# Last pair of expert blocks summed in token order on chip

## The chip, the cores and the metric

The kernel runs on one core of a Trainium2 chip. The metric is the device time of one execution in microseconds (us). The kernel before takes 390.69 us, the median of three runs (390.32 to 391.01).

## What is computed

The reference is a small vision transformer tower over 128 images: a tokenizer (convolution, local and global attention), one attention layer with a LayerNorm, and a mixture of eight experts with a LayerNorm. Five tokens of 256 channels come out per image, 640 tokens in all, held as five tiles of 128. Only the end matters here:

```python
gate_scores = softmax(x @ Wg + bg)
h = relu(einsum('btc,ech->bteh', x, W1) + b1)            # 8 experts, C=256, H=1024
expert_out = einsum('bteh,ehc->btec', h, W2) + b2
topk_scores, topk_idx = top_k(gate_scores, 2)
out = sum(expert_out[topk_idx] * softmax(topk_scores))
h = layernorm(h + out)
```

## The kernel before

The program is written per engine, with hand-set semaphores; each engine works through its list in order. Matrix products are made of three passes with a high and a low part of each operand (`_hi`, `_lo`, type float32r).

Expert 6 (`DENSE`) runs over all 640 tokens. The other experts run over **blocks** of 256 rows: VectorE ranks the tokens (`find_rows`), POOL scatters each token's row to its place in the DRAM scratch `x_rows` by ten indirect DMAs (line 1298), and each block is loaded back, turned and multiplied. The number of blocks depends on the data; here there are six. A hardware loop runs the first `2*loops` blocks (four), and the last two, u=0 and u=1, are written out behind it.

In a block, chunk j of the hidden layer (eight chunks) goes: TensorE `block_hidden` (line 1067) into a PSUM bank, ScalarE relu into `h_f` (711), VectorE copy to `h_hi` (1848) and subtraction to `h_lo` (1850), TensorE `block_outer` two chunks later (1081). Beside this run the weights of the next block: ScalarE makes `w_hi` (721), POOL the even pieces of `w_lo` (`split_low`, 1291), VectorE the odd ones (1833). VectorE's piece j waits for POOL's piece j-1, and its list behind that waits too.

At a block's end ScalarE copies the result to `y_block` (737) and SP stores it to `y_rows`. The expert bias, weighted by the gates, is a plain fp32 product of `gates_t` and `b2_wide` (1089), made at three places of the last pair and added to `acc` by VectorE (1890). When all six blocks are stored, POOL fetches both rows of every token from `y_rows`, one indirect DMA per tile and choice, ten in all (1315). For each tile VectorE adds two gated rows (1943), takes LayerNorm statistics (1946, 1948), POOL raises the variance to the power -1/2 (1186), VectorE normalises (1958), and SP stores the tile (557).

## Time and profile before

| | |
|---|---|
| median of three runs | 390.69 us |
| the profiled execution | 390.63 us |
| its span, first to last instruction | 388.8 us |
| TensorE busy | 344.7 us (89%) |
| VectorE, ScalarE, POOL busy | 267.7, 180.9, 156.8 us |
| mean granted TensorE clock | 0.966 of full speed |

The span is 1.83 us shorter than that execution's own time. Busy shares are averages over stages with different limits: the page shows TensorE above nine tenths in nearly every fortieth of the span but the last three, so the end of the program has to be read by itself, from the timeline and from the chain of work that ended last.

### The profile page before, as it was taken

How to read it: one execution, taken by the hardware profiler on the slowest of the kernel's cores; microseconds unless marked ns; L12 is line 12 of the kernel's file. 1: busy time of each engine (PE TensorE's matmuls, PEld its weight loads, DVE VectorE, ACT ScalarE, POOL GpSimd, SP SyncE). 2: the span in 40 equal slices, each digit the busy share in tenths (PEclk: the TensorE clock that was granted, in tenths of full speed). 3: DMA queues.
4: the chain of work that ended last, by engine and by line, in shares of the span. 5: the costliest groups of instructions: out<-in, count | busy, mean ns of one | idle time of the engine just before them, and what ended most of it. 6: DMA issues, size and time to landing. Idle time of an engine off the chain costs nothing.

```text
span 388.8 us, 6854 instructions
## 1 busy us (share of the span) xinstructions
PE 344.7 (89%) x2274; PEld 303.8 (78%) x2274; DVE 267.7 (69%) x590; ACT 180.9 (47%) x462; POOL 156.8 (40%) x180
## 2 busy tenths in 40 slices
PE   8999999999799989998987999899999999999400
PEld 8898989987798968886556658799989999989400
DVE  1832255877388564967797689786689999977245
ACT  1655565555356555464563230333346776764100
POOL 3442363555464464435102101527614444432173
PEclk9999999999899999999999999989999999999955
DMA  7970054198960000150030003002373665740033
GB/s 269 413 186 3 0 189 182 35 327 245 364 205 0 2 1 3 27 191 2 0 108 1 3 0 108 2 4 83 108 244 110 187 213 162 249 137 29 27 100 102
DMA packets 31158, 44.89 MB, mean 115 GB/s; under 512 B 3884, under 2 KB 25880, under 8 KB 31128
## 3 DMA queue, kind: packets, MB, share of 16 engines
q1 hardware_dynamic: 30168, 41.88, 32.5%
q0 software_dynamic: 960, 2.62, 2.2%
q8 instruction: 17, 0.28, 0.3%
q14 instruction: 13, 0.11, 0.1%
HBM read 34.02 MB, written 10.49 MB: 114 GB/s over the span
## 4 chain that ended last, share of the span: by engine, by line
PE 40%; issue 21%; DVE 19%; POOL 15%; ACT 3%; DMA 1%; POOLq 0%; DVEq 0%; ACTq 0%
PE psum L914 14%; PE psum L831 14%; POOL w_lo L1291 7%; PE psum L815 4%; PE psum L867 3%; POOL x_rows L1298 3%; POOL att_prod L1315 2%; PE psum L781 2%; POOL rs L1186 1%; DVE att_prod L438 1%; DVE patch_lo L1376 1%; ACT kv L625 1%; PE psum L886 1%; DMA att_prod<-y_rows,row_from 1%; DVE prod L1455 1%
## 5 line engine op out<-in xcount | busy, mean ns | idle before, releaser
L1376 DVE TENSOR_TENSOR patch_lo<-psum,patch_hi 126x384 fp32r<-126x384 f32 x72 | 31.9, 484 | 57.1 <-ACT patch_hi L588 57.1
L831 PE MATMUL psum<-conv_hi,patch_hi 126*128 126x258 f32 x180 | 54.5, 303 | 0.0
L1291 POOL TENSOR_TENSOR w_lo<-w_raw,w_hi 128x512 fp32r<-128x512 f32 x23 | 32.6, 1417 | 49.1 <-ACT w_hi L721 49.1
L1196 POOL TENSOR_TENSOR redsum<-redsum,cen 128x258 f32<-128x258 f32 x32 | 25.1, 785 | 67.3 <-ACT cen L598 67.3
L831 PE MATMUL psum<-conv_hi,patch_lo 126*128 126x258 f32 x180 | 51.5, 286 | 0.0
L831 PE MATMUL psum<-conv_lo,patch_hi 126*128 126x258 f32 x180 | 51.3, 285 | 0.0
L711 ACT ACTIVATE h_f<-psum,cols 128x256 f32<-128x256 f32 x48 | 22.8, 475 | 28.4 <-PE psum L1067 21.6
L831 PEld LDWEIGHTS psum<-conv_hi,patch_hi 126*128 126x128 f32 x180 | 34.6, 192 | 0.1
L831 PEld LDWEIGHTS psum<-conv_lo,patch_hi 126*128 126x128 f32 x180 | 34.7, 193 | 0.0
L831 PEld LDWEIGHTS psum<-conv_hi,patch_lo 126*128 126x128 f32 x180 | 34.5, 192 | 0.0
L625 ACT ACTIVATE kv<-psum 128x512 f32<-128x512 f32 x36 | 21.5, 598 | 23.1 <-PE psum L914 23.1
L598 ACT ACTIVATE cen<-psum 128x258 f32<-128x258 f32 x36 | 14.0, 389 | 38.9 <-PE psum L831 38.9
L1850 DVE TENSOR_TENSOR h_lo<-h_f,h_hi 128x256 fp32r<-128x256 f32 x48 | 30.5, 635 | 1.7
L721 ACT ACTIVATE w_hi<-w_raw 128x512 fp32r<-128x512 f32 x48 | 29.9, 623 | 0.9 <-DMA w_raw<-in_L_ffn_W_dram 0.9
L1081 PE MATMUL psum<-w_hi,h_hi 128*128 128x256 f32 x96 | 28.2, 293 | 1.8 <-DVE h_lo L1850 1.4
L1208 POOL TENSOR_SCALAR patches<-lines 128x588 f32<-128x588 f32 x36 | 26.4, 735 | 6.6 <-DMA lines<-in_x_dram 6.6
L914 PE MATMUL psum<-wkv_hi,turn_hi 128*128 128x512 f32 x72 | 28.5, 396 | 0.5 <-DVE turn_lo L1383 0.5
L588 ACT ACTIVATE patch_hi<-psum 126x384 fp32r<-126x384 f32 x72 | 27.5, 436 | 2.4 <-PE psum L815 2.4
L914 PE MATMUL psum<-wkv_hi,turn_lo 128*128 128x512 f32 x72 | 28.3, 394 | 0.0
L914 PE MATMUL psum<-wkv_lo,turn_hi 128*128 128x512 f32 x72 | 28.3, 393 | 0.0
L1067 PE MATMUL psum<-xb_hi,w_hi 128*128 128x256 f32 x96 | 27.9, 290 | 0.0
L815 PE MATMUL psum<-ident,patches 128*126 128x128 f32 x180 | 26.2, 277 | 1.7 <-POOL patches L1208 1.7
(287 smaller groups left out, 973.0 us busy)
## 6 DMA issues: line engine op xcount, KB each, us to landing
w_raw<-in_L_ffn_W_dram SPq DMA_DIRECT2D x14, 1024.0 KB, 5.3
lines<-in_x_dram SPq DMA_DIRECT2D x6, 1764.0 KB, 9.2
x_rows<-zeros SPq DMA_DIRECT2D x1, 3712.0 KB, 17.7
y_rows<-zeros SPq DMA_DIRECT2D x1, 3072.0 KB, 22.7
x_block<-x_rows SPq DMA_DIRECT2D x6, 256.0 KB, 4.3
y_rows<-y_block SPq DMA_DIRECT2D x6, 256.0 KB, 5.8
out_dram<-h SPq DMA_DIRECT2D x5, 128.0 KB, 1.8
conv_raw<-in_L_tok_conv_w_dram SPq DMA_DIRECT2D x1, 588.0 KB, 3.9
```

The source lines that it names most:

```text
L588: nc.scalar.activation(patch_hi[0:K, t % 2, a:b, :], psum[0:K, PATCH_BANK[(2 * t + g) % 3], 0:(b - a) * P], ACT.Copy).then_inc(patch_hi_do ...
L625: nc.scalar.activation(kv[:, v % 2, n, :], src, ACT.Copy).then_inc(result_copied, 1)
L721: nc.scalar.activation(hi(u), raw, ACT.Copy).then_inc(w_hi_done, 1)
L815: last = nc.tensor.transpose(psum[0:K, bank, (k - a) * P:(k - a + 1) * P], patches[:, t % 3, START[k] * PS:START[k] * PS + K], ident[:])
L831: last = nc.tensor.matmul(dst, p, w, start=(m == 0), stop=(m == len(passes) - 1))
L914: last = nc.tensor.matmul(psum[:, bank, 0:width], p, m_w, start=(m == 0 and kind != "qkv"), stop=(m == len(passes) - 1))
L1067: last = nc.tensor.matmul(psum[:, j % 4, 0:BLOCK], w, xt, start=(m == 0), stop=(m == len(passes) - 1))
L1081: last = nc.tensor.matmul(psum[:, EXPERT_BANK + u, a * C:(a + 1) * C], chunk(h, j)[:, cut], w[w_u][:, j, :], start=(j == 0 and m == 0 and ...
L1208: nc.gpsimd.tensor_scalar(patches[:, t % 3, :].rearrange("p (l x) -> p l x", x=PS), lines[:, r, :, col:col + PS], 1.0, 0.0, ALU.mult, ALU. ...
L1291: nc.gpsimd.tensor_tensor(lo(u), raw, hi(u).bitcast(F32), ALU.subtract).then_inc(pool_lo_done, 1)
L1376: V.tensor_tensor(patch_lo[0:K, t % 2, a:b, :], psum[0:K, PATCH_BANK[(2 * t + g) % 3], 0:(b - a) * P].rearrange("p (k t) -> p k t", t=P), ...
L1850: V.tensor_tensor(chunk(h_lo, j), chunk(h_f, j), chunk(h_hi, j).bitcast(F32), ALU.subtract).then_inc(h_split, 1)
```

## The change

The four looped blocks go through DRAM as before. The last two don't: their outputs are scaled by the gate, split in high and low parts, and multiplied on TensorE by 0/1 matrices that bring the rows into token order, straight into one PSUM bank per tile. For that each scattered row carries four more numbers (token number, two gates, the place of its first choice), so rows of `x_rows` are 260 wide instead of 256.

Per tile, a bank receives the bias product (`second_bias`), the four half blocks (`add_last`, a high and a low product each) and, for tiles 2 to 4, `acc` by a product with the identity (`add_acc`, plain fp32). For tiles 0 and 1 VectorE adds `acc`. `acc` itself gets the fetched rows of the earlier blocks (`add_fetched`) while the last block runs. POOL's ten fetches move up: they now wait for the looped blocks' stores alone. In the last block ScalarE writes `h_hi` as a second relu, in place of VectorE's copy. The last block's two halves lie in different banks and finish one after the other (`last_outers`). The last normalisation of tiles 0 to 2 goes to ScalarE (`finish_tile`).

The core of the diff ("..." marks what is left out):

```diff
-        x_rows = nc.dram_tensor("x_rows", [SPARE + TOK, C], F32, kind="Internal").ap()
+        x_rows = nc.dram_tensor("x_rows", [SPARE + TOK, C + TAGS], F32, kind="Internal").ap()
...
 @block.sync
-            store_outputs(2 * loops, 0)
-            store_outputs(2 * loops + 1, 1)
...
 @block.scalar
+            def last_high(b, u):
+                act.wait_ge(row_gates_made, 1)
+                for a in range(2):
+                    if u == 0:
+                        act.wait_ge(hidden_used, J * (b + 2))
+                    else:
+                        act.wait_ge(last_half_done, a + 1)
+                    nc.scalar.activation(last_y(u, a)[0], last_out(u, a), ACT.Copy,
+                                         scale=row_gate[:, 2, u, a:a + 1]).then_inc(y_hi_done, 1)
+            def last_relu(k, e, j):
...
+                for dst, done in ((h_hi, last_hi_done), (h_f, relu_done)):
+                    nc.scalar.activation(chunk(dst, j), psum[:, j % 4, 0:BLOCK], ACT.Relu,
+                                         bias=b1_cols[:, bass.ds(e, 1), j]).then_inc(done, 1)
+            def finish_tile(i):
+                act.wait_ge(minus_mean_made, i + 1)
+                src = acc[:, i, :] if i < DVE_TILES else tile_sum(i)
+                nc.scalar.activation(fin[:, i, 0:C], src, ACT.Identity, bias=minus_mean[:, i:i + 1],
+                                     scale=rs[:, i:i + 1]).then_inc(fin_done, 1)
...
 @block.tensor
-            def second_bias(tiles):
...
+            def second_bias(i):
+                nc.tensor.matmul(tile_sum(i), gates_t[:], b2_wide[:, i, :], start=True, stop=False)
+            def add_last(u, a, i, done=False):
...
+                nc.tensor.matmul(tile_sum(i), one_hot(u, a)[:, cut], hi, start=False, stop=False)
+                pe.wait_ge(y_split, 2 * u + a + 1)
+                last = nc.tensor.matmul(tile_sum(i), one_hot(u, a)[:, cut], lo, start=False, stop=done)
...
+            def add_acc(i):
+                pe.wait_ge(acc_done, i + 1)
+                nc.tensor.matmul(tile_sum(i), ident[:], acc[:, i, :], start=False, stop=False)
+            def last_outers(b, u):
...
+                for a in range(2):
+                    cut = slice(a * P, (a + 1) * P)
+                    for j in range(J - 2, J):
...
+                    last.then_inc(last_half_done, 1)
             def beside(n):
                 if n == 2:
...
-                    second_bias(range(0, 2))
-                if n == 7:
-                    pe.wait_ge(gate_bias_used, 1)
-                    second_bias(range(2, 4))
+                    second_bias(0)
                 if n == J + 4:
-                    pe.wait_ge(gate_bias_used, 2)
-                    second_bias(range(4, T))
+                    pe.wait_ge(y_split, 2)
+                    second_bias(1)
+                if n == J + 7:
+                    pe.wait_ge(relu_done, 16 * loops + 2 * J + 5)
+                    second_bias(2)
+                    for i in range(3):
+                        for a in range(2):
+                            add_last(0, a, i)
...
+            pe.wait_ge(relu_done, 16 * loops + 3 * J)
+            second_bias(3)
+            add_last(1, 0, 0)
+            add_last(1, 0, 1)
+            add_last(1, 1, 0, done=True)
+            add_last(1, 1, 1, done=True)
+            add_acc(2)
+            add_last(1, 0, 2)
+            add_last(1, 1, 2, done=True)
...
+            second_bias(4)
+            add_last(0, 0, 4)
+            add_last(0, 1, 4)
+            add_acc(4)
+            add_last(1, 0, 4)
+            add_last(1, 1, 4, done=True)
...
 @block.gpsimd
-            for j in range(0, J, 2):
-                split_low(2 * loops + 2, 0, j)
-            pool.wait_ge(y_stored, 32 * loops + 48)
...
+            split_low(2 * loops + 2, 0, 0)
+            split_low(2 * loops + 2, 0, 2)
+            link(nc.gpsimd.iota(token_i, pattern=[[1, TOK]], base=SPARE, channel_multiplier=0))
+            nc.gpsimd.tensor_copy(token_no, token_i).then_inc(ids_made, 1)
+            split_low(2 * loops + 2, 0, 4)
+            pool.wait_ge(rows_found, 2)
+            pool.wait_ge(y_stored, 32 * loops + 16)
+            link(nc.gpsimd.tensor_tensor(ve[:, 0:1], all_ones[:, 0:1], all_ones[:, 0:1], ALU.mult))
+            fetch_rows(0)
+            split_low(2 * loops + 2, 0, J - 2)
+            for i in range(1, T):
+                fetch_rows(i)
+            for n, (a, b) in enumerate(TAIL_ROOTS):
...
+                power(rs[:, a:b], ve[:, a:b], rstd_done)
...
 @block.vector
+            def tag_tokens():
+                V.tensor_copy(h1[:, :, GATE:GATE + 2], gt[:, 8:10, :].rearrange("p k t -> p t k")).then_inc(tagged, 1)
...
+                V.tensor_copy(h1[:, :, FIRST], found[:, 0, 0]).then_inc(tagged, 1)
+                dve.wait_ge(tagged, 2)
                 V.tensor_copy(row_to[:], found[:, 0]).then_inc(rows_found, 1)
...
+            def last_split(k, j):
+                dve.wait_ge(relu_done, J * k + j + 1)
+                dve.wait_ge(last_hi_done, j - 1)
+                V.tensor_tensor(chunk(h_lo, j), chunk(h_f, j), chunk(h_hi, j).bitcast(F32), ALU.subtract
+                                ).then_inc(h_split, 1)
...
+            def last_low(u):
...
+                    V.scalar_tensor_tensor(out=lo, in0=last_out(u, a),
+                                           scalar=row_gate[:, 2, u, a:a + 1], in1=hi.bitcast(F32),
+                                           op0=ALU.mult, op1=ALU.subtract).then_inc(y_split, 1)
+            def mark_tokens(u):
...
+                    V.tensor_scalar(one_hot(u, a), token_no, x_block[:, u, a, ID:ID + 1], None, ALU.is_equal
+                                    ).then_inc(one_hot_made, 1)
+            def add_fetched(i):
+                dve.wait_ge(rows_fetched[i], 2 * 16)
...
             def beside(n):
...
-                    V.tensor_tensor(acc[:, a:b, :], psum[:, BIAS_BANK, 0:(b - a) * C].rearrange("p (i c) -> p i c", c=C),
-                                    acc[:, a:b, :], ALU.add).then_inc(gate_bias_used, 1)
+                if n == 6:
+                    gate_rows()
+                if n == J + 2:
+                    last_low(0)
+                if n == J + 3:
+                    mark_tokens(0)
+                if n == J + 4:
+                    mark_tokens(1)
+                if n == J + 5:
+                    add_fetched(0)
+                if n == J + 6:
+                    add_fetched(1)
+                    add_fetched(2)
+                if n == J + 7:
+                    add_fetched(3)
...
+            last_low(1)
+            add_fetched(4)
             for i in range(T):
...
+                dve.wait_ge(combined, i + 1)
+                src = tile_sum(i)
+                if i < DVE_TILES:
+                    dve.wait_ge(acc_done, i + 1)
+                    link(V.tensor_tensor(acc[:, i, :], src, acc[:, i, :], ALU.add))
+                    settle()
+                    src = acc[:, i, :]
+                layer_norm_stats(src, i)
+            for i in range(ACT_TILES, T):
+                dve.wait_ge(rstd_done, len(VAR_ORDER) + i + 1)
+                V.tensor_scalar(fin[:, i, 0:C], tile_sum(i), mv[:, i, 0:1], rs[:, i:i + 1], ALU.subtract, ALU.mult
+                                ).then_inc(fin_done_dve, 1)
```

**The order on VectorE, in the last block and behind it.** Before, from chunk 5's copy (`h_f`, `h_hi`, `h_lo` are the hidden chunk and its parts):

```order
L1848 CAST h_hi<-h_f 128x256
L1850 TENSOR_TENSOR h_lo<-h_f,h_hi 128x256
L1846 REGISTER_ALU
L1848 CAST h_hi<-h_f 128x256
L1850 TENSOR_TENSOR h_lo<-h_f,h_hi 128x256
L1890 TENSOR_TENSOR acc<-psum,acc 128x256
L1848 CAST h_hi<-h_f 128x256
L1850 TENSOR_TENSOR h_lo<-h_f,h_hi 128x256
L1943 SCALAR_TENSOR_TENSOR acc<-att_prod,found,acc 128x256 x2
```

Of the change, from chunk 5's subtraction to the sums of tile 3's fetched rows (`att_prod` holds fetched rows):

```order
L2040 TENSOR_TENSOR h_lo<-h_f,h_hi 128x256
L2095 SCALAR_TENSOR_TENSOR acc<-att_prod,found,acc 128x256
L2098 SCALAR_TENSOR_TENSOR acc<-att_prod,found,acc 128x256
L2038 REGISTER_ALU
L2040 TENSOR_TENSOR h_lo<-h_f,h_hi 128x256
L2095 SCALAR_TENSOR_TENSOR acc<-att_prod,found,acc 128x256
L2098 SCALAR_TENSOR_TENSOR acc<-att_prod,found,acc 128x256
L2095 SCALAR_TENSOR_TENSOR acc<-att_prod,found,acc 128x256
L2098 SCALAR_TENSOR_TENSOR acc<-att_prod,found,acc 128x256
L2040 TENSOR_TENSOR h_lo<-h_f,h_hi 128x256
L2095 SCALAR_TENSOR_TENSOR acc<-att_prod,found,acc 128x256
L2098 SCALAR_TENSOR_TENSOR acc<-att_prod,found,acc 128x256
```

The copies are gone from here, and the sums of fetched rows, which stood behind the last subtraction, stand between the subtractions.

**The order on POOL, from the last block pair's weights on.** Before (`w_lo` are the low weight parts, the first row is piece 4):

```order
L1291 TENSOR_TENSOR w_lo<-w_raw,w_hi 128x512
L1290 REGISTER_ALU
L1291 TENSOR_TENSOR w_lo<-w_raw,w_hi 128x512
L1310 ISA
L1311 TENSOR_TENSOR ve<-all_ones 128x1
L1315 DMA att_prod<-y_rows,row_from 128x256 x10
L1186 TENSOR_TENSOR rs<-ve,minus_half 128x4
L1186 TENSOR_TENSOR rs<-ve,minus_half 128x1
```

Of the change, from piece 2 on:

```order
L1431 TENSOR_TENSOR w_lo<-w_raw,w_hi 128x512
L1457 IOTA att_prod 128x640
L1458 CAST xt_f<-att_prod 128x640
L1430 REGISTER_ALU
L1431 TENSOR_TENSOR w_lo<-w_raw,w_hi 128x512
L1461 ISA
L1462 TENSOR_TENSOR ve<-all_ones 128x1
L1451 DMA att_prod<-y_rows,row_from 128x256 x2
L1430 REGISTER_ALU
L1431 TENSOR_TENSOR w_lo<-w_raw,w_hi 128x512
L1451 DMA att_prod<-y_rows,row_from 128x256 x8
L1325 TENSOR_TENSOR rs<-ve,minus_half 128x1
```

The token numbers are made between pieces 2 and 4, the first two fetches stand ahead of piece 6, and the other eight right behind it.

**The order on TensorE, behind the last block.** Before, nothing. Of the change, the terms of tile 4 (`xt_hi`, `xt_lo` now hold the 0/1 matrices, `xb_hi`, `xb_lo` the scaled outputs):

```order
L1169 MATMUL psum<-b_wide,gates_t 128x256
L1178 MATMUL psum<-xb_hi,xt_hi 128x256
L1180 MATMUL psum<-xb_lo,xt_hi 128x256
L1178 MATMUL psum<-xb_hi,xt_hi 128x256
L1180 MATMUL psum<-xb_lo,xt_hi 128x256
L1187 MATMUL psum<-acc,ident 128x256
L1178 MATMUL psum<-xb_hi,xt_lo 128x256
L1180 MATMUL psum<-xb_lo,xt_lo 128x256
L1178 MATMUL psum<-xb_hi,xt_lo 128x256
L1180 MATMUL psum<-xb_lo,xt_lo 128x256
```

Ten products per tile stand here for tile 4, of which the first and the sixth are plain fp32; most of the terms of tiles 0 to 2 are made earlier, beside the last block.

## Rows read from the trace of the kernel before

**Rows 1.** Stretches: length; busy of PE, PEld, DVE, ACT, POOL; granted clock; DMA share; GB/s.

```profile
366.00:370.00 4.00, 0.00 (x0) 0.00 (x0) 0.00 (x0) 0.00 (x0) 1.62 (x3) 0.89 0.19 67
370.00:380.00 10.00, 0.00 (x0) 0.00 (x0) 4.74 (x12) 0.00 (x0) 7.56 (x9) 0.50 0.39 104
```

**Rows 2.** The chain that ended last: start, duration in us, what.

```profile
367.48 0.20 POOL ve L1311
...
368.27 1.02 POOL att_prod L1315
...
379.70 2.78 DMA att_prod<-y_rows,row_from
...
385.67 0.32 DVE h L1958
```

**Rows 3.** Timeline: the last matmul, the last copy, the last tile's sums and root.

```profile
364.09 0.28 PE L1081 MATMUL psum<-w_hi,h_lo 128*128 128x256 f32 x1
...
364.50 0.60 ACT L737 ACTIVATE y_block<-psum 128x512 f32<-128x512 f32 x1 [1.95 <-PE psum L1081]
...
382.50 1.00 DVE L1943 SCALAR_TENSOR_TENSOR acc<-att_prod,found,acc 128x256 f32<-128x256 f32 x2 [0.45 <-DMA att_prod<-y_rows,row_from]
383.54 0.43 DVE L1946 BATCH_NORM_STATS2 bn<-acc 128x6 f32<-128x256 f32 x1
...
384.45 0.65 POOL L1186 TENSOR_TENSOR rs<-ve,minus_half 128x1 f32<-128x1 f32 x1 [1.27 <-DVE ve L1953]
```

**Rows 4.** Timeline of TensorE: a 256-wide bias product, its successor, a short product.

```profile
357.50 0.70 PE L1089 MATMUL psum<-b_wide,gates_t 40*128 40x256 f32 x2
358.12 0.39 PE L1067 MATMUL psum<-xb_hi,w_hi 128*128 128x256 f32 x1
...
363.97 0.28 PE L1081 MATMUL psum<-w_lo,h_hi 128*128 128x256 f32 x1
```

**Rows 5.** Timeline at the last block's start: POOL's pieces 4 and 6, and who waits.

```profile
349.28 1.43 POOL L1291 TENSOR_TENSOR w_lo<-w_raw,w_hi 128x512 fp32r<-128x512 f32 x1 [2.77 <-ACT w_hi L721]
349.60 1.27 DVE L1848 CAST h_hi<-h_f 128x256 fp32r<-128x256 f32 x1
...
352.47 1.43 POOL L1291 TENSOR_TENSOR w_lo<-w_raw,w_hi 128x512 fp32r<-128x512 f32 x1 [1.76 <-ACT w_hi L721]
...
354.43 0.69 DVE L1833 TENSOR_TENSOR w_lo<-w_raw,w_hi 128x512 fp32r<-128x512 f32 x1
...
355.35 0.42 DVE L1850 TENSOR_TENSOR h_lo<-h_f,h_hi 128x256 fp32r<-128x256 f32 x1
...
356.70 0.28 PE L1081 MATMUL psum<-w_hi,h_hi 128*128 128x256 f32 x1
```

**Rows 6.** Groups of instructions by line and form: busy us, mean ns, idle before.

```profile
L1820 DVE CAST h_hi<-h_f 128x640 fp32r<-128x640 f32 x8 | 3.9, 492 | 6.1 <-ACT h_f L703 6.1
L1285 POOL COPY acc<-h 128x512 f32<-128x512 f32 x2 | 1.2, 606 | 0.0
L1315 POOL DMA_INDIRECT att_prod<-y_rows,row_from x10 | 9.6, 964 | 3.3 <-issue 2.7 <-POOL ve L1311 0.6
L1298 POOL DMA_INDIRECT x_rows<-h,row_to x10 | 10.6, 1056 | 8.2 <-issue 4.5 <-DVE row_to L1782 3.7
```

**Rows 7.** One line (normalisation out of PSUM): duration min/median/max in ns, first and last start.

```profile
L1661 DVE TENSOR_SCALAR h<-psum,mv,rs x5: 534/544/544, 241.8 to 250.2; 128x256 f32<-128x256 f32 x5
```

**Rows 8.** The last looped block's store: its issue; KB and us to landing.

```profile
341.12 0.40 SPq L533 DMA_DIRECT2D y_rows<-y_block  x1
...
y_rows<-y_block SPq DMA_DIRECT2D x1, 256.0 KB, 8.1
```

**Rows 9.** Timeline of the dense expert's start: the places found, TensorE's wait, a scatter.

```profile
262.03 0.17 DVE L1782 CAST row_to<-found 128x10 uint32<-128x10 f32 x1
...
263.51 0.39 PE L1042 MATMUL psum<-w_hi,h_hi 128*128 128x256 f32 x1 [0.19 <-DVE h_lo L1822]
...
273.66 1.16 POOL L1298 DMA_INDIRECT x_rows<-h,row_to  x1 [2.03 <-issue]
```

More of the change, by code:

```diff
@@ L771, in _ @@
                 block(2 * i + 1, 1)
-            block(2 * loops, 0)
-            block(2 * loops + 1, 1, more=False)
+            block(2 * loops, 0, last=True)
+            block(2 * loops + 1, 1, more=False, last=True)
+            for i in range(ACT_TILES):
+                finish_tile(i)
         @block.tensor
@@ L1123, in block @@
                     block_hidden(b, u, j)
-                    block_outer(b, u, j - 2)
+                    block_outer(b, u, j - 2, halves=not more)
                     if more and j == 5:
@@ L1128, in block @@
                     beside(j)
-                for j in range(2):
-                    if more:
-                        block_hidden(b + 1, 1 - u, j)
+                if not more:
+                    last_outers(b, u)
+                for j in range(2 if more else 0):
+                    block_hidden(b + 1, 1 - u, j)
                     block_outer(b, u, J - 2 + j)
@@ L1280, in _ @@
             pool.wait_ge(h1_done, T)
+            link(nc.gpsimd.tensor_copy(h1[:, :, ID], spare[:]))
             nc.gpsimd.memset(chosen[:, T, :], 0.0)
```

195 lines of the change are left out of this document (136 added, 59 removed).

## The prediction

> **What bounds the kernel now.** I read the stretches first, then the chain that ended last, then the timeline of its stations. TensorE's last matmul starts at 364.09 and lasts 0.28, so TensorE is through at 364.37 [rows 3]; in the stretch from 366 to 370 it runs nothing [rows 1]. The span goes on to 388.8. These 24.4 us are a chain in which each station waits for the one before: ScalarE copies the block out at 364.50, the store lands, POOL is released at 367.48, the first fetch is issued at 368.27 and the tenth at 379.70, that one lands 2.78 later, and the last normalisation is over at 385.67 + 0.32 = 385.99 [rows 2, 3]. The reader should see in the chain that nine steps from fetch to fetch take 379.70 - 368.27 = 11.43, so 1.27 each: almost half of the tail is POOL issuing DMAs. From 385.99 to the end are 2.81, the output's DMA. Ahead of 364 TensorE bounds; what is saved there is worth its time only if the other engines follow.
>
> **What goes.** The last pair's way through DRAM (the chain from 364.50 to 367.48), and the ten fetches as a part of the tail: they wait for the looped blocks' stores, the last of which is issued at 341.12 and lands 8.1 later, at 349.2 [rows 8]. What is late next is TensorE's end and what follows it. The sum is made in the time of the profiled span.
>
> **The last block up to its last matmul.** The token numbers (an iota and a cast of 640) stand on POOL ahead of piece 4. POOL idles 2.77 there [rows 5]; a copy of 512 takes 0.606 [rows 6], so 640 take 0.76, and for two such operations 1.5: hidden. An iota that long is in no row; if both cost what `w_lo` costs per element (1.43 for 512), 3.6 in all, piece 4 comes 0.8 late. What POOL runs also holds VectorE up: the copy begun at 349.60, under piece 4, takes 1.27 and ends 0.16 after it [rows 5]. Bounds 0 and 1.0; I take 0, because the idle time is nearest.
> Piece 4 ends at 350.71. POOL then needs 0.79 from its release to the first fetch (367.48 to 368.27, [rows 2]), so two fetches run from 351.5 to 354.0 and piece 6, which began at 352.47 [rows 5], ends at about 355.45. VectorE's own piece 7 waits for it: 355.5 in place of 354.43, with chunk 2's subtraction behind it at about 356.2 in place of 355.35 (its copy is gone to ScalarE). TensorE used that chunk at 356.70 [rows 5]. So whatever TensorE gains before, by one bias product fewer and smaller ones, it waits here, and I let it stand where it stood; the bounds are a gain of 1.0 and a loss of 0.5.
> From there TensorE has the same matmuls plus one more bias product and twelve short products behind chunk 7's first layer. A 256-wide bias product costs 358.12 - 357.50 = 0.62, a short one 364.09 - 363.97 = 0.12 [rows 3, 4], so 0.62 + 12 x 0.12 = 2.06 and the last expert matmul ends at 364.37 + 2.06 = 366.43.
> Are the subtractions in time? VectorE has from 356.2 on six of 0.42 [rows 5], two low halves, six fetched sums up to tile 2 at 0.5 each (two take 1.00, [rows 3]), and four 0/1 marks of 640, for which the nearest row is the 640-wide cast, 0.492 [rows 6]. That is 2.5 + 1.0 + 3.0 + 2.0 = 8.5, done at 364.7, and TensorE wants chunk 7 at 366.43 - 9 x 0.12 = 365.35. Hidden, with 0.6 to spare.
>
> **The fetches.** The other eight follow piece 6 at 355.45. In the tail one step is (9.6 + 2.7) / 10 = 1.23 [rows 6], so the last is issued at 364.1 and landed 2.78 later, at 366.9. Next to a working VectorE the nearest row is the scatter of rows, (10.6 + 4.5) / 10 = 1.51 per step, which gives 368.8. I take 1.23 because nothing heavy stands on POOL any more, and keep the other end.
>
> **Behind the last expert matmul.** ScalarE follows TensorE after 0.13 and copies 512 columns in 0.60 [rows 3]; for the 256 of the second half I take 0.47, so 367.03. VectorE's low part, one sum of 0.5, ends at 367.6 with a handoff of 0.1. The last fetch is there (366.9), tile 4's two sums end at 368.6. Tile 0 and tile 1 cost an addition (0.5 at most) and the statistics: from their start to POOL's start are 384.45 - 383.54 = 0.91, of which 0.1 is the handoff, so 0.8 each and 1.3 with the addition [rows 3]. VectorE could start tile 2 at 371.2, tile 3 at 372.0 and tile 4 at 372.8.
> TensorE has from 367.6 two low products for tiles 0 and 1 (0.24), then for tile 2 an fp32 product (0.62, as a bias product) and four short ones (0.48), for tile 3 four, one and four (1.58), for tile 4 two fp32 and eight short: 2 x 0.62 + 8 x 0.12 = 2.2. That is 367.6 + 0.24 + 1.10 + 1.58 + 2.2 = 372.7, with a handoff 372.8: both engines reach tile 4 together. I add 0.3 for the handoffs between them, so tile 4's statistics start at 373.1, POOL's root at 374.0 and ends at 374.65 (0.65, [rows 3]); the normalisation out of PSUM takes 0.54 [rows 7] and ends at 375.3; with 2.81 for the output the span ends at 378.1.
>
> **The early part.** The tags put two small VectorE operations, 0.17 each by the cast of `row_to`, ahead of the dense expert's second split, for which TensorE already waits at 263.51 [rows 9]: +0.3 (bounds 0 and 0.7). The scatters and block loads move 260 columns in place of 256: 1.6% more bytes, hidden, since a block is loaded while the block before it is computed. The four small operations that find the last pair's rows, and those that make the gates, fall into VectorE's waits.
>
> **The sum.** 378.1 + 0.3 = 378.4 of span, 10.4 less than 388.8. The profiled execution takes 390.63, 1.83 more than its span and 0.06 below the median, which is nothing. 378.4 + 1.83 = **380.2 us**.
>
> **Rivals.**
> 1. *The fetches become the bound.* At 1.51 a step the last one lands at 368.8 + 0.3; tile 4's sums, and all tiles behind them on VectorE, come 1.5 late: 381.7. For it: ten scatters beside VectorE's work took that long; against it: 4.5 of their idle time is mostly one gap [rows 6, 9]. Chance 0.16.
> 2. *VectorE bounds the last block.* If the marks run at the rate of the fetched sums per element (0.5 for 256, so 1.25 for 640), four cost 3.0 more, less 0.6 to spare: 382.6. For it: VectorE's list is the fullest; against it: the cast row. Chance 0.10.
> 3. *TensorE's clock is low in the new tail.* With no work the granted clock is 0.89 on average from 366 to 370 and 0.50 after it [rows 1], which is 1.2 of 2.4 GHz. If the tail's products run so, 5.1 us from 367.6 on become 10.2: 385.3. Against it: TensorE now works on through this time. Chance 0.03.
> 4. *Slower: POOL can't issue beside VectorE.* One of ten scatters came after a gap of 2.03 in place of 0.30 [rows 9]. If each of the eight late fetches meets it, they take 8 x 1.73 = 13.8 longer, less 0.7 to spare: 393.3. It decides from a mean gap of 0.30 + (390.69 - 380.2 + 0.7) / 8 = 1.7 on. Chance 0.04, of which 0.01 about that point.
>    The Trainium skill (SBUF — State Buffer, section "SBUF: two separate sides") says that a VectorE copy in its fast mode locks GpSimd out of the port by which it writes descriptors, and that a DMA of 620 ns then takes about 3100. By that rule an estimate for eight fetches is 8 x 2.5 = 20 us more, so about 400. The trace agrees only in part: scatters beside VectorE's casts took 1056 ns against 964 without [rows 6], and nine of ten met no such gap.
> 5. *The change does less than it says:* should the looped blocks' stores land after 350.7, POOL and piece 6 behind it wait. They land at 349.2 [rows 8], so I put this into the upper bound, as 0.5.
>
> **How the numbers follow.** The forecast has 0.62, with a range of its own from 378.9 (TensorE keeps its gain of 1.0, no loss early) to 381.4. A gain beyond that, because waits overlap that I add up, has 0.05. The range reaches over rivals 1 and 2 and the upper bounds together (iota 1.0, early 0.4): 377.8 to 384.0. A measurement of this kernel can't tell less than 0.2% (0.8 us) from no change. Faster is all but rival 4, 0.96; same 0.01; slower 0.03.
>
> **What would show it.** In the changed profile: the last expert matmul at about 366.7, the last fetch landed by 367.5, tile 4's root at about 374.3, ten fetches between 351 and 367 with steps of 1.2 to 1.3, and a granted clock near 1.00 up to 372. Wrong would be: VectorE waiting for a fetch behind tile 3, POOL's fetches with gaps over 1 us, TensorE waiting over 0.5 us for chunk 6 or 7, or a dense stage later by more than 1 us.

## The result and the profile after

The changed kernel takes **379.00 us** (median of 5 runs, 377.26 to 381.39) where the kernel before, on the same chip, takes 390.69 (median of 5, 390.32 to 392.06): a ratio of 0.9696 (95% interval 0.9662 to 0.9731). Run once more as e11 it took 379.76 and 0.9731 (0.9694 to 0.9768). The forecast was 380.2, with a range from 377.8 to 384.0. The profiled execution of the change is the slowest of its five, 381.39 us with a span of 379.3; the spans of the other four are 374.6 to 377.2. What this execution had that the others had not is told below.

The page of the changed kernel: the span, the busy times, and the chain's shares by engine.

```profile
span 379.3 us, 7000 instructions
...
PE 354.7 (94%) x2324; PEld 313.4 (83%) x2324; DVE 269.6 (71%) x602; ACT 185.5 (49%) x473; POOL 161.0 (42%) x193
...
PE 61%; DVE 24%; issue 6%; ACT 4%; POOL 3%; DVEq 0%; ACTq 0%; POOLq 0%
```

The chain's shares on the page of the kernel before:

```profile
PE 40%; issue 21%; DVE 19%; POOL 15%; ACT 3%; DMA 1%; POOLq 0%; DVEq 0%; ACTq 0%
```

POOL, which issued the fetches in the old tail, has nearly gone from the chain (15% before, 3% now); it is made of TensorE and VectorE. The same stretches as [rows 1]:

```profile
366.00:370.00 4.00, 4.00 (x31) 3.54 (x30) 2.64 (x7) 0.95 (x2) 0.17 (x1) 1.00 0.12 36
370.00:380.00 10.00, 5.00 (x33) 4.17 (x31) 6.00 (x21) 1.76 (x3) 3.48 (x8) 0.96 0.19 66
```

TensorE is busy through 366 to 370 and for 5 us of the next ten, at a granted clock of 1.00 and 0.96 (0.89 and 0.50 before). The stations of the new tail, in the timeline (start, duration, idle time before it and who ended that), answer to [rows 3]:

```profile
368.16 0.47 ACT L793 ACTIVATE xb_hi<-psum,row_gate 128x256 fp32r<-128x256 f32 x1 [2.77 <-PE psum L1226]
...
368.50 0.27 PE L1226 MATMUL psum<-w_hi,h_lo 128*128 128x256 f32 x1
...
368.74 1.06 DVE L2078 SCALAR_TENSOR_TENSOR xb_lo<-psum,row_gate,xb_hi 128x256 fp32r<-128x256 f32 x2 [1.22 <-ACT xb_hi L793]
...
375.04 0.43 DVE L1540 BATCH_NORM_STATS2 bn<-psum 128x6 f32<-128x256 f32 x1 [0.42 <-PE psum L1180]
...
376.02 0.55 POOL L1325 TENSOR_TENSOR rs<-ve,minus_half 128x1 f32<-128x1 f32 x1 [0.50 <-DVE ve L1544]
...
376.61 0.54 DVE L2179 TENSOR_SCALAR h<-psum,mv,rs 128x256 f32<-128x256 f32 x1 [0.28 <-POOL rs L1325]
```

The last expert matmul ends at 368.50 + 0.27 = 368.77. ScalarE copies the first half while TensorE still works on the second (368.16). VectorE waits 1.22 for ScalarE, for no fetch; tile 4's statistics wait 0.42 for TensorE. From the last expert matmul to the end are 379.3 - 368.77 = 10.53, in place of 388.8 - 364.37 = 24.43. Counted from the row numbers (`row_to`) on, so without what the two executions differ by ahead of them, the span goes on for 388.8 - 262.03 = 126.77 before and 379.3 - 264.24 = 115.06 after: 11.7 less, since the last expert matmul comes 2.19 later there.

POOL and VectorE at the last block's start, beside [rows 5], and TensorE's one wait there:

```profile
350.05 1.37 POOL L1431 TENSOR_TENSOR w_lo<-w_raw,w_hi 128x512 fp32r<-128x512 f32 x1
...
352.04 1.02 POOL L1451 DMA_INDIRECT att_prod<-y_rows,row_from  x1 [0.28 <-POOL ve L1462]
353.36 1.15 POOL L1451 DMA_INDIRECT att_prod<-y_rows,row_from  x1 [0.30 <-issue]
...
353.92 2.18 DVE L2019 TENSOR_TENSOR h_lo<-h_f,h_hi 128x256 fp32r<-128x256 f32 x1
...
354.53 1.28 POOL L1431 TENSOR_TENSOR w_lo<-w_raw,w_hi 128x512 fp32r<-128x512 f32 x1
...
356.23 0.38 PE L1162 MATMUL psum<-w_hi,h_hi 128*128 128x256 f32 x1 [1.36 <-DVE h_lo L2019]
...
365.05 1.12 POOL L1451 DMA_INDIRECT att_prod<-y_rows,row_from  x1 [0.30 <-issue]
```

The ten fetches run from 352.04 to 366.2. VectorE's subtraction of the last block's chunk 0, which takes 0.42 when nothing holds it, takes 2.18: it begins under the second fetch and ends at 356.10, 0.29 after piece 6. TensorE waits 1.36 for it. The groups of the stretch from 346 on (busy us, mean ns, idle before), beside [rows 6]:

```profile
L1451 POOL DMA_INDIRECT att_prod<-y_rows,row_from x10 | 10.2, 1023 | 2.9 <-issue 2.6 <-POOL ve L1462 0.3
...
L1458 POOL CAST xt_f<-att_prod 128x640 f32<-128x640 int32 x1 | 1.0, 998 | 0.1
...
L1457 POOL IOTA att_prod<- 128x640 int32 x1 | 0.8, 767 | 0.0
...
L2040 DVE TENSOR_TENSOR h_lo<-h_f,h_hi 128x256 fp32r<-128x256 f32 x6 | 2.5, 422 | 1.5 <-ACT h_f L802 1.3
...
L2086 DVE TENSOR_SCALAR xt_hi<-xt_f,x_block 128x640 fp32r<-128x640 f32 x2 | 1.0, 548 | 0.0
```

**How the runs below are read.** Runs of one kernel lie up to 5.6 us apart (the kernel before beside e5 to e8: 387.4 to 393.0; the change 377.3 to 382.3, with those of e4, which is the same to 0.01 us where the two can differ). In the profiles this difference arises long before the part that is changed: VectorE's choice of experts (`chosen`), ahead of what the edits of e1 and of e3 to e11 touch, comes at 254.98 to 259.26. Intervals of the ratio are 0.3 to 1% wide on either side. Medians are of the runs in the faster of the two states that executions show; one run of e7, 382.43, was in the slower and is left out. So a difference under 2 us is read from the profiles, by distances from one station: the start of POOL's piece 2 in the last but one block. In the change that is 346.84, its last expert matmul ends 21.93 later, its last fetch is issued 18.21 later and its span ends 32.46 later.

| kernel | time, ratio to before (95%) | last expert matmul | last fetch issued | end | end behind the matmul |
|---|---|---|---|---|---|
| change | 379.00, 0.9696 (0.9662 to 0.9731) | 21.93 | 18.21 | 32.46 | 10.53 |
| e11, change again | 379.76, 0.9731 (0.9694 to 0.9768) | 21.94 | 18.22 | 32.45 | 10.51 |
| e1, piece 6 first | 378.52, 0.9690 (0.9644 to 0.9736) | 21.31 | 20.28 | 32.26 | 10.95 |
| e3, fetches late | 394.98, 1.0112 (1.0056 to 1.0169) | 21.30 | 34.09 | 47.25 | 25.95 |
| e4, numbers early | 381.28, 0.9745 (0.9683 to 0.9807) | 21.94 | 18.22 | 32.46 | 10.52 |
| e5, one fetch first | 380.24, 0.9753 (0.9696 to 0.9809) | 21.72 | 18.91 | 32.39 | 10.67 |
| e6, high halves on VectorE | 379.67, 0.9762 (0.9684 to 0.9841) | 21.93 | 18.51 | 32.41 | 10.48 |
| e7, halves together | 379.85, 0.9696 (0.9598 to 0.9794) | 21.55 | 19.25 | 32.59 | 11.04 |
| e8, marks twice | 380.61, 0.9748 (0.9669 to 0.9828) | 22.15 | 18.91 | 32.80 | 10.65 |
| e9, late and warm | 393.29, 1.0056 (1.0021 to 1.0091) | 21.30 | 34.36 | 45.34 | 24.04 |
| e10, sum first | 377.81, 0.9709 (0.9659 to 0.9759) | 21.93 | 18.21 | 32.36 | 10.43 |

e2 is a variant of the kernel before: 390.42, 1.0000 (0.9967 to 1.0033).

### The profile page after: what moved, and what is told of

Its sections match the earlier page's. It is cut to its first block, busy times and chain, and to the rows that moved or that the text cites. A ratio compares the mean times of both kernels' runs of the same rounds, so it can differ in the third digit from the quotient of the medians.

```text
span 379.3 us, 7000 instructions
## 1 busy us (share of the span) xinstructions
PE 354.7 (94%) x2324; PEld 313.4 (83%) x2324; DVE 269.6 (71%) x602; ACT 185.5 (49%) x473; POOL 161.0 (42%) x193
## 4 chain that ended last, share of the span: by engine, by line
PE 61%; DVE 24%; issue 6%; ACT 4%; POOL 3%; DVEq 0%; ACTq 0%; POOLq 0%
PE psum L994 15%; PE psum L911 14%; PE psum L1162 5%; PE psum L895 4%; PE psum L1108 4%; PE psum L1147 4%; PE psum L1122 3%; PE psum L947 3%; DVE h_lo L2019 3%; DVE h_hi L2017 2%; PE psum L861 2%; POOL rs L1325 2%; DVE att_prod L462 1%; DVE w_lo L2002 1%; DVE patch_lo L1528 1%
## 5 line engine op out<-in xcount | busy, mean ns | idle before, releaser
L2019 DVE TENSOR_TENSOR h_lo<-h_f,h_hi 128x256 fp32r<-128x256 f32 x42 | 31.7, 756 | 1.5
L1325 POOL TENSOR_TENSOR rs<-ve,minus_half 128x1 f32<-128x1 f32 x15 | 12.8, 852 | 43.4 <-DVE ve L1544 43.4
L756 ACT ACTIVATE h_f<-psum,cols 128x256 f32<-128x256 f32 x42 | 19.9, 474 | 22.2 <-PE psum L1147 16.8
L1162 PE MATMUL psum<-w_hi,h_hi 128*128 128x256 f32 x92 | 27.3, 297 | 3.1 <-DVE h_lo L2019 2.6
```

Source lines behind the costliest of these rows:

```text
L1162: last = nc.tensor.matmul(dst, chunk(h, j)[:, cut], w[w_u][:, j, :], start=(j == 0 and m == 0 and (halves or a == 0)), stop=(j == J - 1 an ...
L2019: V.tensor_tensor(chunk(h_lo, j), chunk(h_f, j), chunk(h_hi, j).bitcast(F32), ALU.subtract).then_inc(h_split, 1)
```

## The experiments

### Is it the fetches? e3 and e9

e3 puts the fetches and their sums back behind the last block and leaves all else of the change.

```diff
+            split_low(2 * loops + 2, 0, J - 2)
+            pool.wait_ge(y_hi_done, 4)
             pool.wait_ge(rows_found, 2)
...
-            fetch_rows(0)
-            split_low(2 * loops + 2, 0, J - 2)
-            for i in range(1, T):
+            for i in range(T):
                 fetch_rows(i)
...
-                if n == J + 5:
-                    add_fetched(0)
...
             last_low(1)
-            add_fetched(4)
             for i in range(T):
+                add_fetched(i)
                 dve.wait_ge(combined, i + 1)
```

> The changed kernel with the ten fetches put behind the last block's copy-out, as they stood before (POOL issues them when ScalarE has the last high half), and VectorE's ten sums of fetched rows behind the last block too; piece 6 stands ahead of them. Everything else of the change stays, so the last pair doesn't go through DRAM. Theory (the gain is that the fetches are hidden): the first fetch is issued at about 0.8 us after ScalarE's last copy, ten steps of 1.23, the last one landed 2.8 after its issue, then two sums, tile 4's TensorE products, statistics, root and normalisation, 4 us, and 2.2 for the output: some 21 us behind the last expert matmul in place of 10.5, less 1.3 for the wait of TensorE that goes: 388 us, ratio 0.993. Rival (the gain is that the last pair's store and its way through DRAM are gone, and the fetches matter little): under 382 us, ratio under 0.978.

Measured: 394.98, 1.1% slower than the kernel before (0.6 to 1.7%). So without hidden fetches the change gains nothing; the theory's direction holds and the rival falls. But the tail is 25.95 us long, 5 longer than expected. The stretch from 380 to 390 of e3 (columns as in [rows 1]), and behind it tiles 2 and 3 in its timeline:

```profile
380.00:390.00 10.00, 8.04 (x27) 6.17 (x25) 4.16 (x14) 1.76 (x3) 4.26 (x8) 0.50 0.20 66
```

```profile
379.03 1.22 PE L1187 MATMUL psum<-acc,ident 128*128 128x256 f32 x2 [9.91 <-DVE acc L2098]
...
382.95 1.22 PE L1187 MATMUL psum<-acc,ident 128*128 128x256 f32 x2 [0.99 <-DVE acc L2098]
...
385.06 0.43 DVE L1540 BATCH_NORM_STATS2 bn<-psum 128x6 f32<-128x256 f32 x1 [2.17 <-PE psum L1180]
```

TensorE stood for 9.9 us before, its granted clock is 0.50 (1.2 of 2.4 GHz), and VectorE waits 2.17 for a tile's products. The tiles stand one behind the other: sums, products, statistics, then the next tile's sums. e9 tries the clock's part in this.

```diff
+            keep_warm(40, 3)
             add_acc(2)
...
+            keep_warm(4, 3)
             add_acc(3)
...
+            keep_warm(2, 3)
             add_acc(4)
```

> The kernel of e3 (the ten fetches behind the last block) with TensorE kept at work while it waits for the fetched rows: 40 products of the 0/1 identity into an unused bank ahead of tile 2's sum, 4 and 2 ahead of tile 3's and tile 4's. In e3 the tail behind the last expert matmul was 25.95 us where 21 were expected, and TensorE's granted clock in it was 0.50. Theory (most of the missing 5 us is TensorE's clock: per tile the sum of fetched rows, TensorE's products and the statistics stand one behind the other, and at half the clock the products of each of three tiles take 0.9 longer): the granted clock stays near 1.00, a tile's products take 1.2 in place of 2.1, and the tail is 23.2 (22.8 to 23.6). Rival (the serial order alone, the clock matters little): above 25.2.

The same stretch and the same tile of e9:

```profile
380.00:390.00 10.00, 6.61 (x40) 5.41 (x40) 5.62 (x17) 1.76 (x3) 5.82 (x10) 1.00 0.25 81
```

```profile
383.92 0.70 PE L1187 MATMUL psum<-acc,ident 128*128 128x256 f32 x2 [0.52 <-DVE acc L2101]
...
385.13 0.43 DVE L1543 BATCH_NORM_STATS2 bn<-psum 128x6 f32<-128x256 f32 x1 [1.26 <-PE psum L1180]
```

At a clock of 1.00 the wait is 1.26 for each of three tiles, in e3 2.17, 2.17 and 2.25: 2.8 us less, as the theory said. From VectorE's first sum of fetched rows to the end e9 is 3.1 shorter than e3. Of this 1.9 arrive at the end (24.04, between what the theory and the rival gave), because tile 0's rows were there 1.2 us later than in e3 (VectorE's first sum begins at 28.1 from piece 2, in e3 at 26.9) although the first two fetches were issued at the same distance; why they landed later stays open. Of the 4.95 us by which e3's tail exceeded its expectation, the clock is 2.8; that the rest is the serial order of the tiles, which the expectation left out, is read from the timeline and wasn't tried.

### Is the lateness of the dense expert the tags'? e2 and e11

In the change's profile the row numbers (`row_to`) come at 264.24, 2.21 later than in [rows 9]. e2 is the kernel before with the tags and the wide rows alone.

```diff
-        h1 = sb("h1", [P, T, C])
+        h1 = sb("h1", [P, T, C + TAGS])
...
+            tag_tokens()
             split_hidden(0)
...
+                V.tensor_copy(h1[:, :, FIRST], found[:, 0, 0]).then_inc(tagged, 1)
...
+            find_last()
```

> The kernel before, with the part of the change that makes rows 260 wide and gives them their tags, and nothing else: last pair, fetches and tail are the old ones. Theory (as forecast): the tags cost 0.3 us ahead of the dense expert's second split, so 390.7 + 0.3 = 391.0 us, a ratio of 1.001, with row_to cast 0.3 us later than before counted from the end of the last layer norm ahead of the gates. Rival A: the changed kernel's dense expert, 2.2 us late in its profile, is late because of the tags and the wider rows: 392.7 to 393.0, ratio 1.005 to 1.006. Rival B: nothing at all, 390.7.

> The changed kernel once more, to see which part of the distance between its profile and the forecast comes back. Theory (the dense expert came late because TensorE's granted clock was down in two stretches, 140 to 150 and 250 to 262, and not because of the tags): from VectorE's last choice of experts (chosen) to the row numbers' cast 5.2 us in place of 6.1, the same 21.9 and 32.5 from the start of piece 2, and a span of 375 to 378 where the clock between 140 and 150 is 1.00. Rival (the lateness belongs to the change): 6.0 or more from chosen to the cast, span 379 or more.

Measured: e2 390.42 and 1.0000 (0.9967 to 1.0033), which excludes rival A (1.005). From VectorE's last choice of experts to the cast are 4.96 us in the kernel before; in e2, e11 and the nine other variants 5.22 to 5.24: the tags cost 0.27 there. In the change's profile it is 6.12. The stations in that timeline, and behind them three stretches of the same profile, the last from the choice to the cast:

```profile
258.12 0.20 DVE L1894 TENSOR_TENSOR chosen<-choice 128x40 f32<-128x40 f32 x1
...
261.41 0.17 DVE L1923 TENSOR_SCALAR need<-psum 128x8 f32<-128x8 f32 x1 [0.79 <-PE psum L1194]
...
264.24 0.17 DVE L1951 CAST row_to<-found 128x10 uint32<-128x10 f32 x1
```

```profile
95.00:105.00 10.00, 7.66 (x38) 6.58 (x37) 4.30 (x10) 3.77 (x12) 6.08 (x9) 0.83 1.06 328
140.00:150.00 10.00, 8.13 (x41) 6.94 (x40) 2.58 (x6) 4.06 (x12) 5.79 (x9) 0.83 0.00 1
258.12:264.24 6.12, 6.12 (x44) 6.12 (x44) 4.78 (x19) 1.74 (x3) 1.31 (x1) 0.87 0.00 0
```

The same two views of e11, the same kernel:

```profile
254.98 0.20 DVE L1894 TENSOR_TENSOR chosen<-choice 128x40 f32<-128x40 f32 x1
...
260.20 0.17 DVE L1951 CAST row_to<-found 128x10 uint32<-128x10 f32 x1
```

```profile
95.00:105.00 10.00, 7.07 (x46) 5.82 (x45) 4.63 (x10) 4.40 (x14) 5.89 (x9) 1.00 1.09 338
140.00:150.00 10.00, 8.16 (x59) 7.33 (x59) 3.70 (x9) 5.02 (x14) 4.70 (x7) 1.00 0.01 2
254.98:260.20 5.22, 4.66 (x39) 4.57 (x38) 4.68 (x18) 1.51 (x3) 1.53 (x1) 1.00 0.00 0
```

So 0.9 of the 6.12 goes with a granted clock of 0.87 in place of 1.00 between the two stations: VectorE waits 0.79 there for TensorE's ranks (`need`), in e11 not at all. The 3.1 us by which the choice itself comes later than in e11 belong to that execution and not to the kernel. The theory holds: e11's span is 375.4. Which stretch ahead of the choice costs how much isn't shown: the stretch from 140 to 150, which the expectation named, can't be the whole of it, since e10 has 0.83 there too and makes its choice at 255.00. Its clock from 95 to 105 is 1.00, as e11's. Why the clock is granted so in one execution and not in the next, no run shows.

### TensorE's wait at the last block's start: e1, e5 and e4

```diff
+            split_low(2 * loops + 2, 0, J - 2)
             pool.wait_ge(rows_found, 2)
...
-            fetch_rows(0)
-            split_low(2 * loops + 2, 0, J - 2)
-            for i in range(1, T):
+            for i in range(T):
                 fetch_rows(i)
```

> The changed kernel with one edit: POOL makes the last but one low piece (piece 6) before the wait for the looped blocks' stores and before the first two fetches. Theory (the wait that TensorE got in the last but one block, 1.36 us at chunk 1's low half, is VectorE's subtraction held up while POOL issues two fetches and then makes piece 6): piece 6 begins about 2 us earlier, by its high half, the subtraction takes 0.42 to 0.6 in place of 2.18, TensorE waits there for under 0.3, and the end comes 1.0 to 1.4 us earlier, 0.971 - 0.003 = about 0.967 of the time before. The ten fetches end where they ended, because POOL has the same work in all. Rival A (the fetches become the bound): the last one lands where it landed, 3 us after its issue, and with TensorE 1.3 us earlier VectorE now waits for it behind tile 3; the gain is under 0.5 us. Rival B (the wait moves): VectorE is held up by POOL at another subtraction and TensorE waits as long at chunk 0 or 2; no gain.

In the timeline of e1 (POOL's piece 6, VectorE beside it, TensorE's wait, and VectorE's sums of tiles 3 and 4):

```profile
349.78 1.29 POOL L1431 TENSOR_TENSOR w_lo<-w_raw,w_hi 128x512 fp32r<-128x512 f32 x1 [1.54 <-ACT w_hi L766]
...
349.81 1.81 DVE L2001 TENSOR_TENSOR w_lo<-w_raw,w_hi 128x512 fp32r<-128x512 f32 x1
...
352.41 0.38 PE L1162 MATMUL psum<-w_hi,h_hi 128*128 128x256 f32 x1 [0.73 <-DVE h_lo L2018]
...
364.11 0.48 DVE L2094 SCALAR_TENSOR_TENSOR acc<-att_prod,found,acc 128x256 f32<-128x256 f32 x1 [1.31 <-DMA att_prod<-y_rows,row_from]
...
366.74 0.48 DVE L2094 SCALAR_TENSOR_TENSOR acc<-att_prod,found,acc 128x256 f32<-128x256 f32 x1 [0.75 <-DMA att_prod<-y_rows,row_from]
```

All three were partly right. (What the expectation calls chunk 1 is chunk 0 of the last block by VectorE's list.) The wait falls from 1.36 to 0.73, because POOL now holds VectorE's piece 5 (1.81 in place of 0.68) ahead of the same subtraction: rival B for half of it. And VectorE now waits 1.31 and 0.75 for fetches, which come 2.07 later because POOL stood 1.54 for piece 6's high half: rival A for the other half. The end comes 0.2 earlier. e5 tries the middle way.

```diff
+            for k in range(2):
+                fetch_row(0, k)
+                if k == 0:
+                    split_low(2 * loops + 2, 0, J - 2)
...
             for i in range(T):
+                if i == DVE_TILES:
+                    add_fetched(4)
```

> The changed kernel with two edits: POOL issues one fetch, not two, ahead of piece 6, and VectorE adds tile 4's fetched rows behind tile 1's statistics instead of ahead of tile 0's. Counted from the start of POOL's piece 2 in the last but one block, the changed kernel's last expert matmul ends at 21.9, its last fetch is issued at 18.2 and its span ends at 32.5; with piece 6 ahead of all fetches these were 21.3, 20.3 and 32.3. Theory (piece 6 ahead bought 0.6 at TensorE and lost it again because the fetches came 2.1 later and VectorE stood waiting for the last ones): with one fetch ahead the last expert matmul ends at 21.3, the last fetch is issued at 18.2 to 18.5, VectorE waits for no fetch, and the span ends at 31.6 to 31.9, 0.6 to 0.9 us earlier; about 378.2 us. Rival A (VectorE's own list is the bound behind the last matmul, the order doesn't matter): 32.2 to 32.5. Rival B (VectorE is held up by POOL wherever piece 6 stands): last expert matmul at 21.9 as before, end at 32.2 or later.

Measured: 21.72, 18.91 and 32.39. No wait for a fetch is left, but TensorE still waits 1.06 for the same subtraction, and from tile 0's addition on VectorE works without a gap to the last normalisation. Rival B for the first part, rival A for the second. e4 takes the token numbers off POOL's list there.

```diff
-            link(nc.gpsimd.iota(token_i, pattern=[[1, TOK]], base=SPARE, channel_multiplier=0))
-            nc.gpsimd.tensor_copy(token_no, token_i).then_inc(ids_made, 1)
             split_low(2 * loops + 2, 0, 4)
...
             for j in (4, 6):
                 split_low(1, 1, j)
+            link(nc.gpsimd.iota(token_i, pattern=[[1, TOK]], base=SPARE, channel_multiplier=0))
+            nc.gpsimd.tensor_copy(token_no, token_i).then_inc(ids_made, 1)
```

> The changed kernel with POOL's token numbers (an iota and a cast of 640, 0.77 and 1.00 us in the profile) made before the loop of blocks instead of ahead of piece 4 in the last but one block. Theory (as forecast, hidden): no change, 379.0 within 1 us; piece 4 begins within 0.2 us of where it began, counted from the token turn of the last pair's first block, since it waits for its high half. Rival: the two stand on POOL's path to piece 4, the fetches and piece 6, and the end comes 0.8 to 1.8 us earlier.

Measured: 21.94 and 32.46, the change's own distances. Piece 4 begins 3.22 behind piece 2 here and 3.21 in the change, because it waits for its high half:

```profile
349.86 1.38 POOL L1431 TENSOR_TENSOR w_lo<-w_raw,w_hi 128x512 fp32r<-128x512 f32 x1 [1.79 <-ACT w_hi L766]
```

The 1.77 us of iota and cast are hidden, and just so: the wait that they fill is 1.79. The median of 381.28 lies outside the 1 us that was expected; its profiled execution has a granted clock of 0.66 from 95 to 105 and of 0.83 from 140 to 150, long before the edit.

### VectorE's list in the last block: e6 and e8

```diff
-                    if more:
-                        block_split(b + 1, j)
-                    else:
-                        last_split(b + 1, j)
+                    block_split(b + 1, j)
```

> The changed kernel with the last block's high halves put back on VectorE (a cast of 256 ahead of each of six subtractions), which the change had moved to ScalarE. VectorE gets 6 x 0.32 = 1.9 us more between chunk 2 and chunk 7. Theory 1 (as forecast, VectorE has 0.6 to spare there): the last expert matmul ends 1.3 later, at 23.2 from the start of piece 2, and the span ends at 33.7; 380.3 us. Theory 2 (by the profile VectorE idles 1.3 us before chunks 3 and 5, its chunk 7 is ready 0.9 before TensorE takes it, and it idles 1.2 before the last low halves): the last expert matmul ends within 0.3 of 21.9, the end within 0.3 of 32.5.

> The changed kernel with each of the four 0/1 marks made twice: 2.0 us more on VectorE in the last block, all of it between the subtractions of chunks 3 and 5. Theory 1 (VectorE bounds the last block as soon as its list grows by more than the 0.6 us that the forecast left to spare): the last expert matmul ends 1.4 later, 23.3 from the start of piece 2. Theory 2 (idle time before chunk 5, 0.9, and behind it takes it): within 0.5 of 21.9, and the end within 0.5 of 32.5.

e6: 21.93 and 32.41; some 1.9 us more on VectorE cost nothing, theory 2. So the second relu on ScalarE, a part of the change, bought nothing that shows. (The edit takes these relus off ScalarE as well, so VectorE's list isn't all that differs.) e8, which issues each mark twice, adds to VectorE's list alone: it puts its 2.2 us in one place, TensorE gets a new wait of 0.32 for a subtraction, and the last expert matmul ends 0.22 later, the end 0.34 later. Theory 2 again, by the change's distances. In e7 and e8 piece 4 began 4.6 and 4.4 behind piece 2 and not 3.2, so that POOL held chunk 1's subtraction and not chunk 0's, and TensorE waited 0.67 for it. The line of ScalarE in e7:

```profile
350.18 0.63 ACT L766 ACTIVATE w_hi<-w_raw 128x512 fp32r<-128x512 f32 x1 [1.25 <-DMA w_raw<-in_L_ffn_W_dram]
```

Piece 4's high half waited for the DMA of the raw weights: 1.25 in e7, 1.11 in e8, 0.87 in the kernel before, where piece 4 began 4.2 behind piece 2; in the change and in e2, with 3.2, it didn't wait. Beside e7, which shares this, e8's marks may cost up to 22.15 - 21.55 = 0.6.

### The tail: e7 and e10

```diff
-                for a in range(2):
-                    cut = slice(a * P, (a + 1) * P)
-                    for j in range(J - 2, J):
+                for j in range(J - 2, J):
...
+                    for a in range(2):
...
-                    last.then_inc(last_half_done, 1)
+                last.then_inc(last_half_done, 2)
```

> The changed kernel with the last two chunks' twelve products of the second layer in the old order, chunk by chunk, so that ScalarE can copy out the first half only when the second is done too. Theory (the first half's early end hides its copy and its low part): ScalarE copies from 0.13 behind the last expert matmul on for 2 x 0.47, VectorE's first low half comes 0.6 us later and TensorE, whose bias product of 0.62 covers the wait now, stands for 0.5 to 0.7: the span ends 0.5 to 0.7 later, 33.0 to 33.2 from the start of piece 2. Rival (VectorE bounds the tail, and its fifth fetched sum is what tile 0 waits for): under 0.3 later.

From the last expert matmul to the end are 11.04 in place of 10.53, so 0.51 later: the theory. By the station that the expectation named, the end is at 32.59, only 0.13 later, which is the rival's figure; but the last expert matmul itself ended 0.38 earlier here, for the late piece 4 told above. VectorE's wait for ScalarE grows from 1.22 to 1.88, by the 0.6 expected, which a full list of VectorE's would not show:

```profile
368.55 0.88 DVE L2078 SCALAR_TENSOR_TENSOR xb_lo<-psum,row_gate,xb_hi 128x256 fp32r<-128x256 f32 x2 [1.88 <-ACT xb_hi L793]
```

e10 tries to put that wait to use.

```diff
-        DVE_TILES = 2
+        DVE_TILES = 3
...
-            add_acc(2)
             add_last(1, 0, 2)
...
-            last_low(1)
             add_fetched(4)
+            last_low(1)
```

> The changed kernel with two edits of the tail: VectorE adds tile 4's fetched rows in the 1.2 us in which it waited for the last block's high halves (ahead of the last low halves, not behind them), and tile 2's fetched sums are added by VectorE (0.42) in place of TensorE (an fp32 product of 0.43). Theory (behind the last expert matmul both engines are full to within 0.4 us, so only work taken off both, or put into a wait, shortens it): the last fetch lands at 21.0 from the start of piece 2, the sums end at 22.0, the last low halves begin at 22.0 to 22.1 in place of 21.9, tile 4's statistics begin at 27.75 in place of 28.2 and the end is at 32.0 in place of 32.46. Rival (the fetch is the bound there): the low halves begin 0.4 or more later, and the end is at 32.5 or later.

```profile
364.28 0.48 DVE L2094 SCALAR_TENSOR_TENSOR acc<-att_prod,found,acc 128x256 f32<-128x256 f32 x1 [0.76 <-DMA att_prod<-y_rows,row_from]
...
365.20 0.87 DVE L2077 SCALAR_TENSOR_TENSOR xb_lo<-psum,row_gate,xb_hi 128x256 fp32r<-128x256 f32 x2
...
366.61 0.42 DVE L2172 TENSOR_TENSOR acc<-psum,acc 128x256 f32<-128x256 f32 x1 [0.54 <-PE psum L1180]
```

The last fetch lets VectorE go at 364.28 - 342.84 = 21.4, not 21.0, the low halves begin 0.46 later than in the change, and tile 4's statistics start at 28.16. The end is at 32.36, 0.10 earlier: nearer the rival. 377.81 us is the lowest median of the study, but its interval covers that of the change; no version here is shown to beat it.

## Why the prediction was right

**The main step holds.** The tail of 24.4 us becomes 10.5 because the ten fetches run under the last pair; with them behind it (e3) nothing is gained. The forecast's chain from fetch to fetch was the right thing to look at.

**The early part.** 0.3 was forecast, 0.27 measured. Among the signs of a wrong forecast stood a dense stage later by more than 1 us, and the profile shows 2.21; but the other 1.9 belong to that one execution (1.05 up to the choice of experts, 0.88 behind it, where TensorE's clock was 0.87), and in e11 the row numbers come at 260.20, earlier than before. The forecast had no term for this. That is why the profiled span, 379.3, lies above the 378.4 forecast although its tail is shorter. The other four executions of the change have no trace; their spans lie below.

**The last expert matmul.** From the row numbers on, before: 364.37 - 262.03 = 102.34; forecast 2.06 more, 104.40; measured 368.77 - 264.24 = 104.53, in e11 104.69. The sum is right, and TensorE did lose at the last block's start what it had gained: up to chunk 2's second layer (356.70 before, 359.17 after) it comes 0.26 later, where nothing was forecast, and from there takes 1.93 more, where 2.06 was. The place differs: the forecast had VectorE's piece 7 and chunk 2 wait for piece 6; in fact chunk 0's subtraction, already begun, was held until piece 6 was over. Among the signs of a wrong forecast stood a wait of over 0.5 us for chunk 6 or 7; there is none, the 1.36 is for chunk 0.

**POOL.** The iota took 0.77 as estimated, the cast 1.00 in place of 0.76; hidden (e4), but by luck: the room taken was the 2.77 of [rows 5], in an execution where the high half had waited 0.87 for the raw weights' DMA, and without that wait it is 1.79 (e4). Fetch steps: (10.2 + 2.6) / 10 = 1.28, between the 1.23 taken and 1.51. Tile 4's sums begin 4.7 behind the last issue, no fetch of the change took over 3.8 to land, and VectorE waited for none.

**VectorE.** Two marks are 1.0 busy, 0.5 each, as taken. The slack was mis-sized: 0.6 forecast, and 1.9 more cost nothing (e6). In the change's timeline VectorE idles 0.43 and 0.89 in the last block, and chunk 7's subtraction ends at 366.60, 0.94 before TensorE takes it at 367.54.

**The tail** is where 380.2 came out too high. From the last expert matmul to tile 4's statistics: forecast 373.1 - 366.43 = 6.67, measured 375.04 - 368.77 = 6.27, since an fp32 sum of TensorE's took 0.43 by the chain (0.62 taken). From there to the end of the normalisation 2.11 in place of 2.2. The output: 379.3 - 377.15 = 2.15 in place of 2.81, the largest miss: before, SP issued the last of its five stores at 386.6, 0.6 behind the last normalisation, and now at 377.2, right behind it. Together 1.15 us. That 380.2 and 379.0 lie as far apart is in part luck: the median's execution has a span of 377.0, where the sum with the measured terms gives 377.3, and 2.0 outside the span, where 1.83 was taken; and executions of this one kernel lie 4 us apart.

**The rivals.** *1, fetches as the bound:* no, but near. Fetches 2.07 later (e1) made VectorE wait twice, and in e10 the last fetch lets VectorE go at 21.4, 0.5 ahead of where the change begins its last low halves and 1.4 ahead of the sums that need it. *2, VectorE bounds the last block:* no (e6, e8). *3, a low clock:* not in the change, 1.00 and 0.96; e3 shows the mechanism, and e9 its price, 0.9 us per tile. *4, POOL can't issue beside VectorE:* no gap was over 0.30 and no fetch over 1.15 us. What the Trainium skill (SBUF — State Buffer, section "SBUF: two separate sides") says of a DMA that grows to about 3100 ns beside a VectorE copy didn't show with these VectorE operations: from issue to landing the fetches have a median of 3.1 us, 2.9 in the old tail, and the longest on POOL in any run took 1.28. *5, late stores:* no; POOL's first fetch follows its own operation after 0.28 and waits for no DMA.

## What to carry to other kernels

A chain of DMA issues in the tail is worth what it takes if its data can be had earlier; split the data by when they are ready, and give the late part another way. Then ask of the tail not what was taken away but which engines fill it: here TensorE and VectorE are nearly full behind the last low halves (VectorE idles 0.42 and 0.28), and every rearrangement gained 0.2 us at most. Where the clock moves the total by more than the edit, compare distances from a station just ahead of the edit, not medians.

## What the runs showed of the hardware

- A VectorE copy or subtraction that began under a POOL subtraction ended only when POOL's was over. In the change's timeline from 290 us on, 12 subtractions of 0.42 did so and ended 0.27 to 0.29 behind POOL's, and 6 copies of 0.28 ended 0.15 or 0.16 behind it. Those that began with POOL's or up to 0.26 ahead of it took their usual time. One of 0.68 took 1.81 in e1 (0.55 past POOL's end). Two that began ahead of POOL's piece, but under a fetch, were held too: one of 0.42, 0.61 ahead, took 2.18 (the change), and one of 0.68, 0.22 ahead, took 2.09 (e5); why these, no run shows. Moving POOL's piece moved the hold to another VectorE operation and didn't end it (e1, e5).
- After TensorE had stood for 9.9 us its granted clock was 0.50 to the end (e3); with dummy products in between it stayed at 1.00 (e9).
- Executions of the same kernel differ in TensorE's granted clock: 0.83 against 1.00 from 95 to 105 and from 140 to 150, 0.87 against 1.00 from the choice of experts to the row numbers (the change and e11). Their spans are 379.3 and 375.4, though from the row numbers to the end they take 115.1 and 115.2. Over the 13 profiles the choice comes at 254.98 and 255.00 where the clock from 95 to 105 was 1.00 (e10, e11), at 255.65 to 258.12 where it was 0.83, and at 258.23 to 259.26 where it was 0.66; no run sets this clock by itself.
